# Perceiver block on one core: the order of early transfers on SyncE's queue, and of two VectorE steps

### What does this kernel compute?

```python
def reference(x, ctx, ...):               # x (1,128,256), ctx (1,12544,256), float32
    n = layernorm(x)
    q, k, v = heads(n @ Wq.T + bq), heads(ctx @ Wk.T + bk), heads(ctx @ Wv.T + bv)   # 16 heads of 16
    x = x + merge(softmax(q @ k.T / 4) @ v) @ Wo.T + bo
    x = x + mixer(layernorm(x))            # in-projection, conv of 4 taps, scan over the 128 tokens, out-projection
    h = butterfly(layernorm(x) @ W_exp + b_exp, up_weights)       # 10 stages over 1024
    h = butterfly(gelu(h + up_bias), down_weights)
    return x + h @ W_con + b_con + down_bias
```

### What does the change do?

On SyncE, chunk 4's context is asked for right behind chunk 3's, ahead of the shift's row. The two transfers of the expanding weights stand behind chunk 2's K copies in step 0, and no longer behind the shift's row. On VectorE, `wk_lo` is made between the normed x and the copy of its transpose, instead of behind that copy.

```diff
@@ sync
             load_context(peeled(3))
+            load_context(peeled(4))
             sp.wait_ge(rows_ready, 1)
             sp.wait_ge(scored, 4)
             load_shift(shift_in)
-            for i in range(2):
-                sp.dma_start(up_y[i][:, :], A["w_exp"][i]).then_inc(up_in, 16)
...
             def step(k):
-                if k.has(4):
+                if k.has(4) and k.number != 0:
                     load_context(k.later(4))
                 if k.has(2):
                     stack_k(k.later(2))
+                if k.number == 0:
+                    for i in range(2):
+                        sp.dma_start(up_y[i][:, :], A["w_exp"][i]).then_inc(up_in, 16)
@@ vector
-            layer_norm(x_tok, 1, scores[0])
-            dve.wait_ge(wk_rounded, 1)
-            dve.tensor_tensor(wk_lo[:, :, :], wk[:, :, :], wk_hi[:, :, :], ALU.subtract).then_inc(wk_split, 1)
+
+            def low_of_wk():
+                dve.wait_ge(wk_rounded, 1)
+                dve.tensor_tensor(wk_lo[:, :, :], wk[:, :, :], wk_hi[:, :, :], ALU.subtract).then_inc(wk_split, 1)
+
+            layer_norm(x_tok, 1, scores[0], low_of_wk)
             lower_context(peeled(0))
```

### What does the profiler show before the change?

The page is one execution under the profiler, slowest core; times in us unless marked ns, Lnnn a source line. Parts: engine busy times, 40 slices in busy tenths (PEclk is TensorE's granted clock), DMA queues, the critical chain, the costliest instruction groups (busy, mean ns, idle before and its releaser), DMA issues.

```text
span 405.1 us, 13563 instructions
## 1 busy us (share of the span) xinstructions
PE 384.2 (95%) x5368; PEld 358.1 (88%) x5368; DVE 206.5 (51%) x297; ACT 273.9 (68%) x391; POOL 336.5 (83%) x246
## 2 busy tenths in 40 slices
PE   7596999999999999999999999999999999798987
PEld 6585999999999999999999999999999999676966
DVE  6631664356644745754643357447434833126773
ACT  4255686868686868686868686868686867553651
POOL 5015999999999999999999999999999999898010
PEclk9988999999999999999999999999999999989999
DMA  6729567496576566857555656495565572992000
GB/s 181 240 84 320 163 242 269 162 357 233 181 233 204 206 180 229 288 171 249 212 202 207 193 222 259 155 299 220 198 213 194 224 254 110 283 376 76 0 2 13
DMA packets 36191, 82.06 MB, mean 203 GB/s; under 512 B 5392, under 2 KB 6816, under 8 KB 33104
## 3 DMA queue, kind: packets, MB, share of 16 engines
q1 hardware_dynamic: 32464, 59.10, 41.5%
q0 software_dynamic: 3424, 22.24, 17.0%
q10 hardware_dynamic: 288, 0.52, 0.4%
HBM read 42.78 MB, written 0.13 MB: 106 GB/s over the span
## 4 chain that ended last, share of the span: by engine, by line
PE 84%; DVE 6%; DMA 5%; ACT 2%; issue 2%; SPq 1%; DVEq 0%; ACTq 0%
PE scores L467 25%; PE acc L482 22%; PE k_ps L436 16%; PE v_ps L453 16%; DMA k_stack<-k_lo 3%; DMA raw<-ctx_dram 1%; PE acc L534 1%; DVE probs L1075 1%; PE k_ps L706 1%; PE scores L700 1%; DVE top L965 1%; ACT probs L733 1%; PE k_ps L690 0%; SPq L257 0%; PE scores L545 0%
## 5 line engine op out<-in xcount | busy, mean ns | idle before, releaser
L733 ACT ACTIVATE probs<-scores 128x1024 f32<-128x1024 f32 x192 | 186.4, 1027 | 80.8 <-PE scores L467 80.8
L467 PE MATMUL scores<-q_stack,k_stack 128*128 128x256 f32 x784 | 118.1, 293 | 8.8 <-ACT probs L733 5.3
L467 PEld LDWEIGHTS scores<-q_stack,k_stack 128*128 128x128 f32 x784 | 102.2, 191 | 19.8 <-issue 13.1
L881 DVE TENSOR_TENSOR c_lo<-raw,c_hi 128x512 fp32r<-128x512 f32 x49 | 97.7, 1995 | 5.0 <-ACT c_hi L728 5.0
L1237 POOL TENSOR_TENSOR prod<-down_y,stage_w 128x1024 f32<-128x1024 f32 x40 | 97.1, 2449 | 2.8 <-DMA stage_w<-down_w_dram 1.8
L1237 POOL TENSOR_TENSOR prod<-up_y,stage_w 128x1024 f32<-128x1024 f32 x40 | 97.5, 2464 | 0.9
L482 PE MATMUL acc<-probs,v_sb 128*32 128x128 f32 x3136 | 96.6, 276 | 0.0
L482 PEld LDWEIGHTS acc<-probs,v_sb 128*32 128x32 f32 x3136 | 83.3, 110 | 6.6 <-issue 0.4
L899 DVE TENSOR_TENSOR v_sb<-v_ps,bv 128x512 f32<-128x512 f32 x49 | 33.8, 691 | 102.2 <-PE acc L482 102.2
L887 DVE SCALAR_TENSOR_TENSOR k_lo<-k_ps,bk,k_hi 128x256 fp32r<-128x256 f32 x98 | 42.8, 478 | 56.5 <-ACT k_hi L716 56.4
L1242 POOL TENSOR_TENSOR up_y<-prod 128x512 f32<-128x512 f32 x40 | 54.3, 1379 | 1.6
(11 more groups left out here) (159 smaller groups left out, 306.8 us busy)
## 6 DMA issues: line engine op xcount, KB each, us to landing
k_stack<-k_hi SPq DMA_DIRECT2D x96, 256.0 KB, 2.5
raw<-ctx_dram SPq DMA_DIRECT2D x49, 256.0 KB, 2.8
k_stack<-k_lo SPq DMA_DIRECT2D x49, 256.0 KB, 2.5
stage_w<-up_w_dram POOLq DMA_DIRECT2D x10, 1024.0 KB, 6.1
stage_w<-down_w_dram POOLq DMA_DIRECT2D x10, 1024.0 KB, 5.9
up_y<-w_exp_dram SPq DMA_DIRECT2D x2, 512.0 KB, 4.2
down_y<-w_con_dram POOLq DMA_DIRECT2D x2, 512.0 KB, 5.8
in_w<-in_w_dram SPq DMA_DIRECT2D x1, 1024.0 KB, 6.9
```

Of the source, the lines that this page charges most:

```text
L467: last = pe.matmul(scores[i % 2][:, j * 2 * NQ:(j + 1) * 2 * NQ], k_stack[par][:, j, g, t * TK:(t + 1) * TK], q_stack[:, :, j, g, :], star ...
L733: return act.activation(to, ps, ACT.Exp, scale=DH ** -0.5)
L881: return dve.tensor_tensor(c_lo[par][:, :, :], raw[par][:, :, :], c_hi[par][:, :, :], ALU.subtract)
```

### How fast was the old version?

| what | before |
|---|---|
| time, median of 3 | 404.64 us (403.39 to 405.15) |
| profiled execution | 406.86 us, span 405.1 us |
| TensorE matmul busy | 384.2 us (95%) |
| ScalarE busy | 273.9 us (68%) |
| GpSimd busy | 336.5 us (83%) |
| first scores of chunk 1 / 2 / 3 / 4, chain of waits and timeline | 28.44 / 41.14 / 48.00 / 54.82 us |
| last exponentials of chunk 0 end | 26.25 us |
| context chunk, request to landing, median of 49 | 2.8 us |

### What did the forecast say?

A missing transfer was taken to bound chunk 1's stretch, and TensorE the steady loop behind it. The sum was 404.6 - 5.9 + 0.6 = 399.3 us, between 397.0 and 401.8, with 0.87 for faster.

### Faster or slower?

Run time went up by 0.83%.

| what | before | after |
|---|---|---|
| time, median of 20 each | 405.1 us (403.0 to 409.0) | 407.8 us (406.0 to 410.8) |
| profiled execution, its span | 406.86 us, 405.1 us | 407.06 us, 405.2 us |
| weighting of chunk 1 / 2 / 3 begins | 39.26 / 46.05 / 52.87 us | 33.29 / 45.27 / 52.05 us |
| GpSimd's first butterfly instruction | 34.23 us | 39.20 us |
| second layer norm begins | 366.35 us | 361.82 us |

The changed kernel takes 1.0083 times as long, 95% interval 1.0067 to 1.0099: slower by 0.8%. So the traces tell where time moved, and the medians how much.

The account below looks back on a forecast made before the run.

Parts of the forecast that it names:

- The wait for chunk 4's context goes, 5.9 us: Chunk 1's step: chunk 4's context lands near 24.5 us, before ScalarE is free, so the step takes 5.9 us less.
- Chunk 5's context costs 0.6 us: After chunk 2's K and the expanding weights, chunk 5's context lands near 35 to 36 us, giving back about 0.6 us.
- strongest way to no gain: Chunk 5's context lands near 40 us behind the weights, opening the same hole one step later, at 405.2 us.
- The median landing of 2.8 us: Time from request to landing, used to put chunk 4's context near 24.5 us after a request near 21.1.
- wk's low part ahead of the copy of the turned x, zero: Before K's first product: xn_T some 0.1 us later, the context's low part 0.4 earlier; both needed, so zero.
- The shorter front does not run into the butterflies: Near the end GpSimd waits 9.5 us for ScalarE, so a front 5 us shorter meets no butterflies.

### Why was the prediction wrong?

The prediction said 399.3 us and faster; the kernel became slower, 407.8 against 405.1 us. The main cause of the loss is that the expanding weights, moved behind chunk 2's K, reach GpSimd 5.0 us later. Its butterflies therefore still run when the attention ends, and two instructions of VectorE's second layer norm fall beside them and take 2.02 and 2.40 us instead of 0.16 and 0.41. With one GpSimd stage of one slab left out the changed kernel took 402.9 us, 4.9 less, while the kernel before without that stage took 404.9. With the weights put back and only chunk 4's context early it took 404.4 us.

- **The wait for chunk 4's context goes, 5.9 us: right.** The weighting of chunk 1 began at 33.29 instead of 39.26 us, 6.0 earlier.
- **Chunk 5's context costs 0.6 us: the first step that failed.** It was expected near 35 to 36 us where ScalarE wants it at 34, which is 1 to 2 us late, and no step of the sum makes 0.6 of that. It landed at 39.5, 9.2 us after its request, behind 1 MB of expanding weights and K and beside 1 MB of stage weights. This gave 5.2 of the 6.0 us back: chunk 2's weighting began at 45.27 instead of 46.05. The prediction had named this as its strongest way to no gain, at 405.2 us; the 2.6 us above that have another cause. With chunk 5's request put ahead of the weights ScalarE did not wait for it, and that weighting began at 41.29 us. The median landing of 2.8 us, over 49 requests, was no measure for one behind megabytes; chunk 4's own 5.6 us behind one megabyte was nearer.
- **wk's low part ahead of the copy of the turned x, zero: right within the noise.** Done alone it took 404.1 us, within its interval of no change.
- **The shorter front does not run into the butterflies: the second step that failed, and the one that set the sign.** It was read from GpSimd's wait of 9.5 us for ScalarE, which is slack for GpSimd's results. What bound was another thing: GpSimd's last large multiplies had ended at 365.09 us, and the layer norm began at 366.35, 1.3 us later. In the changed kernel the multiplies ended at 367.86 and the layer norm began at 361.82. The collision costs 4.8 us in the trace: a 128x1 product 2.02 us instead of 0.16, the normed x 2.40 instead of 0.41, and TensorE 0.92 us more at a lower granted clock after 3.87 us of idle time. Nothing in the prediction counted that moving the weights moves GpSimd's start.

The layer norm's 4.5 us from 366.35 to 361.82 are not all gain of the change. The execution profiled before stood 1.8 us above its median, with TensorE waiting 1.87 us for the last K copy:

```profile
354.28 1.18 PE L467 MATMUL scores<-q_stack,k_stack 128*128 128x256 f32 x8 [1.87 <-DMA k_stack<-k_lo]
```

With only wk's low part moved, in an execution of 403.56 us, this wait was 0.51 us, GpSimd began at 33.02, its last large multiplies ended at 361.71 and the layer norm began at 363.12. Measured from there, the changed kernel has GpSimd begin and end 6.2 us later and the layer norm begin only 1.3 us earlier: 4.8 lost and 1.3 gained make the 3.5 us between the two profiled executions.

The Trainium skill, SBUF — State Buffer, section "Who interferes with whom", says that a VectorE instruction with two SBUF inputs, or in a two-port mode, and a GpSimd instruction that reads SBUF exclude each other for the whole instruction. The traces agree for two inputs: the 128x1 product reads two SBUF operands and took 2.02 us beside the multiply. No run shows which mode the normed x ran in. In the kernel with chunk 5's context ahead of the weights, the copy of the turned x, which reads PSUM, took 0.42 us in the middle of such a multiply.

The medians can be split by the runs with the GpSimd stage left out: it takes 4.9 us off the changed kernel and 0.3 off the kernel before, and between the two kernels without it lie 2.0 in favour of the change. 4.9 - 0.3 - 2.0 = 2.6, against 2.7 measured, holds whatever the cause, since it is the same difference taken by a detour. Where the 2.0 come from stays open. The traces of the changed kernel and the one before have 0.8 at chunk 2's weighting, but with the stage left out on both sides that weighting began at 44.94 us with the change and at 44.48 without. A shorter wait for the last K copy would fit (1.87 us in the profiled execution before, 0.43 without the stage, none with the change); it was not tried by itself.

### What carries over to other kernels?

Before an expected gain is counted, ask which work on a second engine runs beside the part that moves forward, and compare the end of its last instructions with the start of the next latency-bound stage: 1.3 us of distance was all that a front expected to be 5 us shorter had to spend. A wait for an engine's result does not measure this; here the layer norm and the multiplies collided with no semaphore between them. A transfer moved back to make room for another has its own consumer: follow that to its last instruction too, and price a request behind megabytes by a request that stood there, not by the median.

### What did the runs show of the hardware?

GpSimd did not pay for the collisions at the end: its pair of 128x1024 multiplies took 4.71 us where nothing of the layer norm ran beside it and 4.67 in the collision, while single VectorE instructions grew by about 2 us. VectorE paid most where many small instructions followed each other, 8.82 us for eight taps that took 2.44. In the loop both paid: of the kernel before, GpSimd's pair of additions at 333.85 us took 2.98 us with VectorE's low part of the context beside it, which took 1.35, against 2.04 and 0.69 where each ran alone.

The times of one kernel's executions go along with the mean granted clock, though not strictly. Of 31 executions of the kernel before, those at 0.996 took 403.5 to 404.3 us and those at 0.987 took 406.3 to 407.2, but two at 0.991 took 403.4 and 403.9. The changed kernel reached 0.992 once in 20 executions and stood at 0.979 to 0.987 in the others, which fits the added stretch of low clock behind the layer norm.
